# Looking up one more pair of fields for tiles 2 to 7, and turning the first tile's fields two lookups sooner

### What is the reference?

```python
# ids (1024, 39) int; 39 tables (v, 32) f32, v from 1000 to 125000; dense_ctx (1024, 16)
e = jnp.stack([tbl_f[ids[:, f]] for f in range(39)], axis=1)          # (1024, 39, 32)
def cin(h0, h, W):                                                     # W: (F0*Fi, 128)
    return jnp.einsum('bid,bjd,ijk->bkd', h0, h, W.reshape(F0, Fi, K))
conv1 = cin(e, e, W1)
conv2 = cin(e, conv1[:, :64], W2)
z = jnp.sum(jnp.concatenate([conv1[:, 64:], conv2], axis=1), axis=2)   # (1024, 192)
h = jnp.concatenate([z, dense_ctx], axis=1)                            # (1024, 208)
h = relu(h @ W_top1 + b_top1)                                          # 512
h = relu(h @ W_top2 + b_top2)                                          # 256
y = h @ W_top3                                                         # (1024, 1)
```

### Which lines change?

The last pair of looked-up fields (`kept`, in the third go) is no longer gathered in tiles 2 to 7: its tables stay in a buffer of their own, ids come by one broadcast DMA per tile, ScalarE and VectorE make the one-hot matrix, TensorE looks it up into `fresh[0]` at the end of quarter 0 of the tile before, and VectorE picks and sums in quarter 1. That is 12 gathers out of 280. The transposes of the quarter that next writes `fresh` wait for the pick. For room, the fourth shifted array has one buffer, not two. In the head the first tile's second and third go are turned after 11 and 13 lookups instead of 12 and 15, the remaining three lookups are placed behind that, TensorE's warm-up is 6 matmuls instead of 12, and its first transposes come after 15 lookups, not 16. ScalarE sets a quarter apart before it copies the last go, not after.

```diff
@@ -45,6 +45,9 @@
 FIRST = 4
 TURN_BEHIND = 2
+FIND_IN = 0
 ALU = mybir.AluOpType
 ACT = mybir.ActivationFunctionType
 AXIS = mybir.AxisListType
@@ -53,6 +56,8 @@
 ARRAYS_OF = [(0, 1), (1, 2), (0, 2), (1, 3), (0, 3), (2, 3), (0, 4)]
+ROOMS = [2] * (NARR - 1) + [1]
 LAST_USE = [max(k for k, of in enumerate(ARRAYS_OF) if a in of) for a in range(NARR)]
@@ -64,8 +69,8 @@
 HEAD = 2
 EACH = 8
-TURN_AT = (6, 12, 15)
-WARM_UP = 12
+TURN_AT = (6, 11, 13)
+WARM_UP = 6
@@ -125,6 +130,9 @@
     npairs = len(pairs)
     jobs = [(t, i) for t in range(HEAD) for i in range(npairs)]
+    kept = pairs[-1]
+    assert kept[0] // PART == GOES - 1
     head_cuts = (0, 2, 5, npairs, npairs + (npairs + 1) // 2, len(jobs))
     table_cuts = list(range(0, npairs, 2)) + [npairs]
@@ -155,11 +163,17 @@
         tok = sb("tok", [P, 2, STEPS, HALF + KX])
+        kept_tables = sb("kept_tables", [P, 2, EACH * D])
+        kept_ids = sb("kept_ids", [P, 2 * P])
+        kept_mask = sb("kept_mask", [P, TILES - HEAD, 2, EACH])
+        kept_one_hot = sb("kept_one_hot", [P, 2 * P])
+        kept_picked = sb("kept_picked", [P, 2 * EACH * D])
         x_apart = sb("x_apart", [P, 2, STEP, QUAD * GI])
         xt = sb("xt", [KX, 2, 2 * GT])
-        arrays = sb("arrays", [KX, 2, NARR - 1, 2 * GT])
+        arrays = sb("arrays", [KX, 2, NARR - 2, 2 * GT])
+        left = sb("left", [KX, 2 * GT])
         prod = sb("prod", [P, 2, NPROD, 2 * GT])
         m_sum = sb("m_sum", [P, HM, P])
@@ -193,6 +207,7 @@
         one_hot = [sums(2 * P) for _ in range(2)]
         picked = [sums(2 * EACH * D) for _ in range(2)]
         row_of = late(HEAD * NF).bitcast(I32)
+        kept_row_of = late(2 * (TILES - HEAD)).bitcast(I32)
         row_mask = late(HEAD * NF * EACH).rearrange("p (t f c) -> p t f c", t=HEAD, c=EACH)
         w_pair_turned = early(NPROD * HALF).rearrange("p (k n) -> p k n", n=HALF)
         w_final1_turned = early(GSLOTS * HALF).rearrange("p (k n) -> p k n", n=HALF)
@@ -211,6 +226,9 @@
         last_z1 = gram[:, 0, :]
         last_h1 = [fresh[0][:, 0:P], fresh[1][:, 0:P], acc[:, 0:P], gram[:, 1, 0:P]]
         last_h2 = [misc[:, 0:P], gram[:, 2, 0:P]]
+        def room_of(a, quarter):
+            return arrays[:, quarter % 2, a - 1] if a < NARR - 1 else left
         def cf(name):
             return const[:, cols[name][0]:cols[name][1]]
@@ -275,6 +302,10 @@
             return len([i for tile, i in jobs if tile < t or (tile == t and pairs[i][0] // PART <= c)])
+        def gathers_of(part):
+            t, c = divmod(part, GOES)
+            return PART - len([f for f in (lookups if t < HEAD else kept) if f // PART == c])
@@ -304,6 +335,7 @@
             sp.dma_start(w_final1[:, :, :], ap["w_final1"]).then_inc(s_wfinal1, 16)
             sp.dma_start(w_final1_turned, ap["w_final1_turned"]).then_inc(s_wfinal1, 16)
+            sp.dma_start(kept_tables[:, :, :], ap["head_tables"][:, len(lookups) - 2:, :]).then_inc(s_kept_tables, 16)
             sp.dma_start(w_layer2[:, :, :], ap["w_layer2"]).then_inc(s_wlayer2, 16)
             sp.dma_start(w_top1_z1[0:HALF, :], ap["W_top1"][0:HALF, :]).then_inc(s_wtop, 16)
             sp.dma_start(w_top1_z2[:, :], ap["W_top1"][HALF:HALF + K2, :]).then_inc(s_wtop, 16)
@@ -316,10 +348,10 @@
             def build_arrays(quarter):
                 sp.wait_ge(xt_ready, 2 * (quarter + 1))
                 for a, row, field, rows in pieces():
-                    if quarter >= 2:
-                        sp.wait_ge(prod_ready[LAST_USE[a]], 2 * (quarter - 1))
-                    sp.dma_start(arrays[row:row + rows, quarter % 2, a - 1, :], xt[field:field + rows, quarter % 2, :])\
-                      .then_inc(array_ready[a][quarter % 2], 16)
+                    if quarter >= ROOMS[a]:
+                        sp.wait_ge(prod_ready[LAST_USE[a]], 2 * (quarter - ROOMS[a] + 1))
+                    sp.dma_start(room_of(a, quarter)[row:row + rows, :], xt[field:field + rows, quarter % 2, :])\
+                      .then_inc(array_ready[a][quarter % ROOMS[a]], 16)
             for quarter in range(end):
                 build_arrays(quarter)
@@ -337,7 +369,7 @@
                         pool.wait_ge(fields_turned, part - RING + 1)
                     for i in range(PART):
                         f = c * PART + i
-                        if t < HEAD and f in lookups:
+                        if f in (lookups if t < HEAD else kept):
                             continue
                         pool.indirect_dma_start(
                             out=x[:, part % RING, i, :], out_offset=None, in_=ap[f"tbl_{f}"],
@@ -361,9 +393,28 @@
                                             start=True, stop=True)
                 last.then_inc(lookup_done, 1)
+            def find_kept(t):
+                n = t - HEAD
+                if n == 0:
+                    pe.wait_ge(s_kept_tables, 16)
+                pe.wait_ge(kept_one_hot_ready, n + 1)
+                pe.wait_ge(xt_ready, 2 * (QUARTERS * (t - 1) + FIND_IN + 2) + 1)
+                for k in range(2):
+                    rows = table_rows[kept[k]] // EACH
+                    last = nc.tensor.matmul(fresh[0][:, k * EACH * D:(k + 1) * EACH * D],
+                                            kept_one_hot[0:rows, k * P:(k + 1) * P], kept_tables[0:rows, k, :],
+                                            start=True, stop=True)
+                last.then_inc(kept_found, 1)
             def transposes(quarter):
                 t, q = divmod(quarter, QUARTERS)
                 pe.wait_ge(fields_copied, 2 * (t + 1))
+                found = min((quarter - FIND_IN - 3) // QUARTERS, TILES - HEAD)
+                if found >= 1:
+                    pe.wait_ge(kept_picked_ready, found)
                 for g in range(2):
                     if quarter >= 1:
@@ -453,13 +504,16 @@
                                             start=(k == 0), stop=(k == T2 // P - 1))
                 last.then_inc(y_done, 1)
-            for at in range(len(jobs)):
+            for at in range(TURN_AT[GOES - 1] + 2):
                 look_up(at)
             pe.wait_ge(s_const, 16)
             for _ in range(WARM_UP):
                 nc.tensor.matmul(fresh[0][:, 0:P], cf("ident"), cf("ident"), start=True, stop=True)
             transposes(0)
             transposes(1)
+            for at in range(TURN_AT[GOES - 1] + 2, len(jobs)):
+                look_up(at)
             pe.wait_ge(w_ready, 1)
             for quarter in range(end):
@@ -483,6 +537,8 @@
                 if 1 <= quarter < end - 1:
                     gram_sums(quarter - 1, 0)
                     gram_sums(quarter - 1, 1)
+                if HEAD <= t + 1 < TILES and q == FIND_IN:
+                    find_kept(t + 1)
             def keep_warm(n):
@@ -538,6 +594,19 @@
                 act.wait_ge(s_head_ids[i], 16)
                 nc.scalar.activation(at, at.bitcast(I32), ACT.Abs, bias=cf("near"), scale=1 / EACH).then_inc(near_ready, 1)
+            def load_kept_ids(t):
+                n = t - HEAD
+                if n >= 1:
+                    act.wait_ge(kept_one_hot_ready, n)
+                act.dma_start(kept_ids[:, :].bitcast(I32), ap["kept_ids"][n * 2 * P:(n + 1) * 2 * P].partition_broadcast(P))\
+                   .then_inc(s_kept_ids, 16)
+            def find_kept_near(t):
+                act.wait_ge(s_kept_ids, 16 * (t - HEAD + 1))
+                nc.scalar.activation(kept_ids[:, :], kept_ids[:, :].bitcast(I32), ACT.Abs, bias=cf("near"),
+                                     scale=1 / EACH).then_inc(kept_near, 1)
             def copy_fields(t, c0, c1):
                 act.wait_ge(fields_turned, GOES * t + c1)
@@ -653,11 +722,15 @@
                 t, q = divmod(quarter, QUARTERS)
                 if q == 0:
                     load_dense(t)
+                if HEAD <= t + 2 < TILES and q == QUARTERS - 2:
+                    load_kept_ids(t + 2)
+                if HEAD <= t + 1 < TILES and q == 0:
+                    find_kept_near(t + 1)
                 if quarter >= 2:
                     keep_sums(quarter - 2)
+                set_apart(quarter)
                 if t + 1 < TILES and q == 2:
                     copy_fields(t + 1, CUT, GOES)
-                set_apart(quarter)
                 if t + 1 < TILES and q == 1:
                     copy_fields(t + 1, 0, CUT)
                 if quarter + 2 < end:
@@ -704,6 +777,48 @@
                 row = cf("row").rearrange("p (t f c) -> p t f c", t=1, f=1).to_broadcast([P, HEAD, NF, EACH])
                 nc.vector.tensor_tensor(row_mask, of, row, ALU.is_equal).then_inc(masks_ready, 1)
+            def find_kept_rows():
+                f0, f1 = kept
+                of = kept_row_of.rearrange("p (t f) -> p t f", f=2)
+                nc.vector.tensor_single_scalar(of, ids[:, HEAD:, f0:f1 + 1:f1 - f0], EACH - 1, ALU.bitwise_and)\
+                  .then_inc(kept_rows_found, 1)
+                dve.wait_ge(kept_rows_found, 1)
```

(67 more changed lines are left out.)

### What did one profiled run look like?

The page is one execution under the profiler, slowest core; times in us unless marked ns, Lnnn a source line. Parts: engine busy times, 40 slices in busy tenths (PEclk is TensorE's granted clock), DMA queues, the critical chain, the costliest instruction groups (busy, mean ns, idle before and its releaser), DMA issues.

```text
span 467.3 us, 12846 instructions
## 1 busy us (share of the span) xinstructions
PE 418.0 (89%) x5254; PEld 307.1 (66%) x5254; DVE 361.4 (77%) x612; ACT 250.4 (54%) x520; POOL 292.2 (63%) x284
## 2 busy tenths in 40 slices
PE   2667459869999999999999997999899999999997
PEld 2436226546777777776777775768576767768787
DVE  3998589968897798779778968788678958879531
ACT  2204024662666566666576746673666638563651
POOL 5777777777788777777777877777777740000000
PEclk9988599998999999999999999999999999999999
DMA  8931666666656666566656664666466663766000
GB/s 249 382 83 35 169 167 160 164 163 162 170 137 155 175 159 165 149 169 157 160 144 168 170 164 99 169 165 162 119 151 171 165 164 98 168 158 169 26 1 0
DMA packets 32009, 69.66 MB, mean 149 GB/s; under 512 B 10968, under 2 KB 16480, under 8 KB 31824
## 3 DMA queue, kind: packets, MB, share of 16 engines
q1 hardware_dynamic: 22720, 64.18, 51.5%
q0 software_dynamic: 8960, 4.61, 5.5%
q10 hardware_dynamic: 272, 0.07, 0.1%
HBM read 12.59 MB, written 0.00 MB: 27 GB/s over the span
## 4 chain that ended last, share of the span: by engine, by line
POOL 62%; issue 19%; PE 11%; DVE 3%; DMA 3%; ACT 0%; POOLq 0%; SPq 0%; DVEq 0%
POOL x L342 62%; PE acc L386 4%; DVE prod L788 3%; DMA arrays<-xt 2%; PE misc L414 2%; PE gram L403 2%; DMA x<-in_tbl,ids 1%; DMA ids<-in_ids 1%; DVE tok L764 0%; PE misc L445 0%; PE gram L424 0%; PE misc L424 0%; POOLq L132 0%; PE misc L435 0%; PE fresh L372 0%
## 5 line engine op out<-in xcount | busy, mean ns | idle before, releaser
L342 POOL DMA_INDIRECT x<-in_tbl,ids x280 | 292.0, 1043 | 88.2 <-issue 85.0
L386 PE MATMUL acc<-prod,w_pair 117*32 117x256 f32 (+1 forms) x3584 | 206.9, 388 | 21.5 <-DVE tok L764 12.8
L386 PEld LDWEIGHTS acc<-prod,w_pair 117*32 117x32 f32 (+1 forms) x3584 | 114.1, 112 | 105.2 <-issue 16.9
L788 DVE TENSOR_TENSOR prod<-xt,arrays 117x512 f32<-117x512 f32 (+1 forms) x256 | 166.7, 691 | 18.9 <-DMA arrays<-xt 17.4
L788 DVE TENSOR_TENSOR prod<-arrays 117x512 f32<-117x512 f32 x192 | 124.3, 687 | 38.0 <-DMA arrays<-xt 37.6
L403 PE MATMUL gram<-x_apart,tok 128*103 128x156 f32 x512 | 74.3, 298 | 0.1
L403 PEld LDWEIGHTS gram<-x_apart,tok 128*103 128x103 f32 x512 | 67.9, 169 | 3.4 <-issue 3.4
L586 ACT ACTIVATE m_sum<-gram 64x640 f32<-64x640 f32 (+1 forms) x62 | 42.4, 684 | 45.9 <-PE gram L403 30.1
L591 ACT ACTIVATE g_sum<-gram 32x384 f32<-32x384 f32 (+2 forms) x155 | 63.3, 408 | 1.8
L558 ACT ACTIVATE x_apart<-tok 32x312 f32<-32x312 f32 x128 | 59.9, 468 | 1.7
L569 ACT ACTIVATE xt<-fresh 117x512 f32<-117x512 f32 x64 | 34.7, 595 | 46.2 <-PE fresh L372 46.0
(11 more groups left out here) (65 smaller groups left out, 173.3 us busy)
## 6 DMA issues: line engine op xcount, KB each, us to landing
arrays<-xt SPq DMA_DIRECT2D x352, 156.0 KB
x<-in_tbl,ids POOLq DMA_INDIRECT x280, 3.6
prod<-in_head_tables SPq DMA_DIRECT2D x4, 512.0 KB, 7.8
w_layer<-in_w_layer SPq DMA_DIRECT2D x1, 1280.0 KB, 14.9
prod<-in_head_ids SPq DMA_DIRECT2D x2, 512.0 KB, 9.6
prod<-in_head_ids SPq DMA_DIRECT2D x2, 384.0 KB, 7.2
w_top<-in_W_top SPq DMA_DIRECT2D x1, 512.0 KB
w_final<-in_w_final SPq DMA_DIRECT2D x1, 384.0 KB, 10.7
```

Of the source, the lines that this page charges most:

```text
L342: pool.indirect_dma_start(out=x[:, part % RING, i, :], out_offset=None, in_=ap[f"tbl_{f}"], in_offset=bass.IndirectOffsetOnAxis(ap=ids[:, ...
L386: last = nc.tensor.matmul(acc[s * D:(s + 1) * D, half * ACC:(half + 1) * ACC], w_pair[0:rows, k, half * HH:(half + 1) * HH], by_s[:, s, :, :],
L788: nc.vector.tensor_tensor(prod[0:rows, quarter % 2, k, lo:hi], operands[0][:, lo:hi], operands[1][:, lo:hi], ALU.mult).then_inc(prod_ready ...
```

### How long did it take before?

| what | value |
|---|---|
| median of three runs | 467.64 us |
| profiled execution: its own time / its span | 469.06 / 467.3 us |
| TensorE matmuls | 418.0 us busy, 89% |
| VectorE | 361.4 us busy, 77% |
| GpSimd | 292.2 us busy, 63%, last gather issued at about 380 us |
| ScalarE | 250.4 us busy, 54% |
| TensorE busy in 112 to 165, 165 to 217, 217 to 269 us | 53.00 of 53, 51.37 of 52, 51.90 of 52 us |
| TensorE busy in 269 to 321, 321 to 373 us | 48.56 of 52, 48.80 of 52 us |
| TensorE instructions in the span | 5254 |

### What was predicted before the run?

TensorE's backlog was taken to bound the kernel from 112 to 269 us, the gathers after that. The sum was 467.6 - 8.3 - 3.5 + 6.6 = 462.4 us; predicted 462.2 us, range 456.5 to 467.0.

### Did it help?

Slower: a run takes 1.3% more time than it did.

The changed kernel took 472.44 us, the median of four runs (470.41 to 476.64), against 467.55 us before (four runs, 463.13 to 473.36). The ratio is 1.0132, with a 95% interval of 1.007 to 1.0194: the change made the kernel slower by about 1.3%. All ratios here compare only those runs of a kernel that lie within 1.5% of its fastest, while medians and bounds are those of all its runs, so that a ratio can differ from that of two medians. The profiled execution took 470.41 us, its span is 468.5 us.

A forecast was written before the change was run, and what follows sets the result against it.

The forecast's parts named there:

- Gathers land late, VectorE turns late, and the 8.3 us that TensorE waits for it go: Between 269 and 410 us: with 12 gathers fewer, TensorE's 6.8 + 1.5 = 8.3 us of waits for late turns go.
- The earlier turns in the head bring 3.5 us: In the head: two lookups leave the path before the turn at 39.20 us; first transposes and TensorE's backlog move 3.5 us earlier.
- Lookups cost 6.6 us: In the stretch that TensorE bounds: six added lookups of 1.1 us each cost 6.6 us.
- VectorE's work per lookup and the single array fit into idle time: On VectorE: 2.0 us per lookup and the single left array fit into its idle time, adding nothing to the sum.
- the strongest way to slower: Pick behind VectorE's turns and first product; if late, transposes stand 2.8 us in six tiles, about 479 us; slower over 2%: 0.04.
- The gathers end near 364 us: On GpSimd: 12 gathers fewer save 16.2 us of its time, so gathers end near 364 us, ahead of need.

### Why the forecast of a faster kernel was wrong

The forecast was 462.2 us, 5.4 us under the 467.6 of before; measured were 472.44 us, slower by 1.3%. The main cause: the change puts two waits into TensorE's path in each of six tiles, beside the lookups that were counted. In quarter 1 TensorE's transposes stand 0.1 to 1.75 us for VectorE's pick of the looked-up rows (5.6 us in all in the trace), and in quarter 2 they stand 0.49 us for ScalarE's copy of the third go of fields (2.9 us in all). With the pick put ahead of VectorE's turns and the copy put back ahead of ScalarE's settings apart, and nothing else changed, the steps of these quarters lose 5.6 us and, but for one late gather, the 2.9; the ratio to the kernel before fell from 1.0132 to 0.9946 (0.9863 to 1.0029), the median of all runs from 472.44 to 468.58 us. With the gathers of six tiles left out the same two edits took the kernel from 465.8 to 457.28 us, where the kernel before without them takes 458.15. Put into the forecast's own sum, the two waits (8.5 us) give 470.9 us instead of 462.4, within the changed kernel's runs (470.41 to 476.64).

Step by step:

- *Gathers land late, VectorE turns late, and the 8.3 us that TensorE waits for it go.* Right. TensorE's quarters behind late gathers, 14.10, 13.46 and 12.95 us before where the others take 11.15, are 11.64 or 11.65 after: 7.1 us of gather waits are gone, and 0.49 us a quarter of the copy's wait has come. The kernel before without the gathers of tiles 2 to 7 takes 458.15 us, so some 9 us were all that there was to win by gathers.
- *The earlier turns in the head bring 3.5 us.* Right where it was looked for: 4.3 us at the third quarter, 3.0 us once the first lookup was done. But it isn't a gain that adds to the first. Alone, in the kernel before, it made the time 473.41 us, slower by 1.8%: the lead only lengthened VectorE's wait for the gathers (25.3 us instead of 17.4), and the gathers themselves took longer (296.8 us instead of 292.0).
- *Lookups cost 6.6 us.* A little less: 1.03 us on TensorE each, 0.87 us in a step that nothing else disturbs. The first one cost more, with a stand of 2.16 us for its one-hot matrix and a granted clock of 0.50 (1.2 GHz) for some 3 us behind it.
- *VectorE's work per lookup and the single array fit into idle time.* The step that failed. For the array it held: with both waits removed and the gathers left out, every step but those of the lookups is as long as in the kernel before without gathers. For the pick it didn't: VectorE's 0.68 us fit in its idle time by length, but the pick stood behind two turns and the first product, and TensorE's next transposes, which overwrite the looked-up rows, waited for its place in the order. The forecast named this as the strongest way to slower and priced it at 2.8 us a tile, but only for a VectorE that runs late, and gave slower by over 2% a chance of 0.04; it came at 0.9 us a tile with a VectorE that waits for no gather.
- *ScalarE's new order was left out of the sum,* at nothing and without a reason. It puts four settings apart (1.9 us) in front of a copy that TensorE needs; the wait is the 0.49 us a tile above.
- *The gathers end near 364 us.* Wrong: 12 of them fewer moved the last one's start by 4.3 us, from 379.76 to 375.49, and busy time not at all. It did not set this kernel's end, for VectorE waited for no gather; it sets the next one's: with the pick alone put ahead, gathers were 7.26 us late in one tile and took the gain back.

In the profiled pair the terms add up from the end of the first lookup's step to the end of tile 6: 5.6 us for the pick, 2.9 for the copy, 2.5 in the steps of the lookups (net of waits that the kernel before had there), 0.8 in one other wait, less 7.1 of late gathers, is 4.7 us. Over that stretch the changed kernel went from 2.99 us ahead to 1.76 us behind, 4.75 us. What stays open is the part that the profiled pair doesn't show. Its difference is 1.2 us and that of the medians 4.9; the changed kernel's runs lie between 470.41 and 476.64 us, and no trace of a long one was taken. Of the 7.9 us between the traces of the changed kernel and of the one with both edits, the gathers left out of each, the two waits make 5.6; 3.0 us lie around the first lookup and are not shown to be the edits'. Nor is it shown why the change's wait for the pick is 5.6 us with the gathers and 2.6 us without.

### What carries over to other kernels?

Price a small operation by its place in each engine's order, not by its length: ask which instruction of the engine that sets the pace waits for it, and what stands in front of it in its own engine's queue. When a new step borrows a buffer (here the bank of the transposes), the release of that buffer belongs ahead of work that can wait. And gains that unblock different limits need not add: here a faster start in front of the stream of gathers only lengthened the wait for the stream.

### What did the runs show of the hardware?

A gather's time on GpSimd goes with what VectorE does. Most gathers take 0.94 us, but some take 2 to 5, and these end shortly behind one of VectorE's products. GpSimd's and VectorE's timelines of the changed kernel:

```profile
280.65 1.12 POOL L374 DMA_INDIRECT x<-in_tbl,ids  x1 [0.30 <-issue]
282.07 4.09 POOL L374 DMA_INDIRECT x<-in_tbl,ids  x1 [0.30 <-issue]
286.46 0.94 POOL L374 DMA_INDIRECT x<-in_tbl,ids  x1 [0.30 <-issue]
...
281.66 1.27 DVE L905 TENSOR_TENSOR prod<-xt,arrays 117x512 f32<-117x512 f32 x2
282.86 1.27 DVE L905 TENSOR_TENSOR prod<-arrays 117x512 f32<-117x512 f32 x2
284.06 1.28 DVE L905 TENSOR_TENSOR prod<-xt,arrays 117x512 f32<-117x512 f32 x2
286.93 0.78 DVE L881 STREAM_TRANSPOSE tok<-acc 128x256 f32<-128x256 f32 x2 [1.59 <-PE acc L437]
```

Three pairs of products, each with two inputs in SBUF, ran without a gap until 284.06 + 1.28 = 285.34 us; the gather that began within them ended at 286.16, 0.82 us after. In the kernel before, after the first 60 us, six of the eight gathers over 1.6 us end 0.81 to 0.83 us after such a run of products, the longest of 4.91 and 5.17 us among them, and the other two 0.23 us after a product; in the changed kernel six of eleven end 0.82 or 0.83 us after one, and five 0.22 to 0.24. The Trainium skill, page "GPSIMD Engine Reference", section "Key points", says that GpSimd shares its SBUF interfaces with VectorE and contends with VectorE instructions that have two SBUF inputs. The trace of the kernel before agrees in part: of the 236 gathers after the first 60 us the 23 that meet no product take 0.94 or 0.95 us, and all that take longer meet one; but 77 gathers that lie within products from start to end take 0.94 or 0.95 us too, so a product beside a gather is not enough to lengthen it.

Taking 12 of 280 gathers away while giving VectorE more to do left GpSimd's busy time at 291.6 us. That VectorE's added work is what raised the mean from 1043 to 1088 ns was not tried by itself; with the earlier head alone, which adds nothing to VectorE's work and only shifts it, the mean rose too, to 1060 ns, and with the pick alone put ahead, the same work in another order, the 268 gathers took 294.7 us.
